# Weight chunks loaded at the pace of the looks, and no products ahead of the first projection

### What is the reference?

```python
q, k, v = (split_heads(x @ W) for W in (Wq, Wk, Wv))
qc, kc = q - q.mean(-1, keepdims=True), k - k.mean(-1, keepdims=True)
scores = (qc @ kc.T + q_var[:, None] * k_var[None, :]) / D
x = layernorm(x + merge(softmax(scores) @ v) @ Wo)
h = silu(tlin(x, w1, s1)) * tlin(x, w2, s2)      # tlin(x, w, s) = x @ w.T * s
h = gelu(tlin(h, h1, sh1))
h = gelu(tlin(h, h2, sh2))
x = layernorm(x + tlin(h, w3, s3))
```

### What was edited?

GpSimd looks at 14 chunks in place of 16, and VectorE at 8 in place of 6. A look no longer follows each load from the third to the eighteenth: look n comes after load `LOAD_AT_LOOK[n]`, which is 2, 3, 4, 6, 7, 9, 10, 12, 13, 15, 16, 18, 19 and 21, so that all 22 loads are issued ahead of the last look. What a look waits for in row units is unchanged: look n waits until 8(2+n)+1 units are done. The 18 products at the head of TensorE's program are gone.

```diff
-WARM_START, WARM_NORM = 18, (12, 4, 3, 1, 5)
+WARM_NORM = (12, 4, 3, 1, 5)
...
-POOL_LOOKS, LOOK_BEHIND, FIRST_LOOK_GROUP = 16, 2, 2
+POOL_LOOKS, FIRST_LOOK_GROUP = 14, 2
+
+
+LOAD_AT_LOOK = [2 + 19 * n // (POOL_LOOKS - 1) for n in range(POOL_LOOKS)]
...
                 load_chunk(m)
                 if m + W_AHEAD < len(chunks):
                     stage_chunk(m + W_AHEAD)
-                if LOOK_BEHIND <= m < LOOK_BEHIND + POOL_LOOKS:
-                    look(m - LOOK_BEHIND)
+                for n in range(POOL_LOOKS):
+                    if m == LOAD_AT_LOOK[n]:
+                        look(n)
...
             pe.wait_ge(warm_set, 1)
-            keep_warm(WARM_START, ring[0])
             units = iter(range(UNITS))
```

### What does the profiler show before the change?

One profiled execution on the slowest core, in us unless ns is written; L12 is line 12 of the kernel. 1 busy time (PEld: TensorE's weight loads), 2 busy tenths in 40 slices (PEclk: granted clock), 3 DMA queues, 4 the chain that ended last, 5 costly groups with the idle time before them and its releaser, 6 DMA issues.

```text
span 357.9 us, 9180 instructions; the slowest of 8 cores (348.7 to 357.9 us)
## 1 busy us (share of the span) xinstructions
PE 326.3 (91%) x3975; PEld 193.9 (54%) x3975; DVE 223.5 (62%) x301; ACT 218.9 (61%) x405; POOL 112.3 (31%) x156
## 2 busy tenths in 40 slices
PE   6999998987989899999999999667969999999994
PEld 3346253543445444454544546432557888888884
DVE  3564998885798898888988887143155721211225
ACT  1585322784878787888878888753865643323343
POOL 4117529123858434553245544710000000000000
PEclk9999999898999999999999999986999999999999
DMA  7555373989979864606433123670000000000001
GB/s 178 183 186 170 115 237 78 218 177 250 208 200 232 238 250 129 215 34 209 154 119 114 29 98 121 133 282 2 2 5 2 0 1 2 0 0 2 0 1 59
DMA packets 17898, 41.44 MB, mean 116 GB/s; under 512 B 3171, under 2 KB 8883, under 8 KB 17855
## 3 DMA queue, kind: packets, MB, share of 16 engines
q0 software_dynamic: 7424, 24.21, 24.1%
q1 hardware_dynamic: 10431, 16.61, 15.9%
HBM read 35.86 MB, written 16.48 MB: 146 GB/s over the span
## 4 chain that ended last, share of the span: by engine, by line
PE 73%; DVE 9%; DMA 6%; issue 5%; ACT 5%; POOL 1%; SPq 0%; ACTq 0%; POOLq 0%
PE ps_row L1062 20%; PE ps_sum L920 13%; PE ps_row L868 13%; PE ps_col L907 11%; DVE part_max L683 6%; PE ps_col L844 4%; PE ps_col L819 3%; ACT probs L585 3%; DMA w_rows<-in_ffn_w 3%; DMA x_in<-in_x_keys 2%; PE ps_col L1062 2%; PE ps_row L819 1%; PE ps_col L893 1%; DMA weights<-w_rows 1%; PE ps_sum L833 1%
## 5 line engine op out<-in xcount | busy, mean ns | idle before, releaser
L683 DVE TENSOR_REDUCE part_max<-ps_row 128x2 f32<-128x1024 f32 x128 | 152.3, 1221 | 23.3 <-PE ps_row L868 20.6
L585 ACT ACTIVATE probs<-ps_col 128x512 f32<-128x512 f32 x256 | 137.3, 598 | 40.7 <-PE ps_col L907 38.5
L907 PE MATMUL ps_col<-Q,K 108*32 108x512 bf16 x1024 | 93.2, 393 | 0.2 <-ACT probs L585 0.2
L868 PE MATMUL ps_row<-K,Q 108*32 108x512 bf16 x1024 | 86.6, 386 | 6.9 <-DVE part_max L683 3.5
L920 PE MATMUL ps_sum<-probs,V 128*17 128x256 f32 (+1 forms) x928 | 85.1, 411 | 4.5 <-ACT probs L585 4.5
L1062 PE MATMUL ps_row<-hid,weights 128*128 128x512 f32 x256 | 59.9, 396 | 0.0
L868 PEld LDWEIGHTS ps_row<-K,Q 108*32 108x32 bf16 x1024 | 33.3, 110 | 40.4 <-DVE part_max L683 12.1
L1062 PEld LDWEIGHTS ps_row<-hid,weights 128*128 128x128 f32 x256 | 48.1, 188 | 11.6
L907 PEld LDWEIGHTS ps_col<-Q,K 108*32 108x32 bf16 x1024 | 33.5, 97 | 32.5 <-ACT probs L585 11.1
L779 DVE TENSOR_TENSOR hid<-raw,hid 128x512 fp32r<-128x512 f32 x24 | 16.5, 690 | 48.5 <-ACT hid L639 48.4
L920 PEld LDWEIGHTS ps_sum<-probs,V 128*17 128x17 f32 x928 | 29.3, 100 | 25.2 <-ACT acc L544 7.2
(11 more groups left out here) (106 smaller groups left out, 259.7 us busy)
## 6 DMA issues: line engine op xcount, KB each, us to landing
weights<-w_rows POOLq DMA_DIRECT2D x22, 512.0 KB, 6.1
w_rows<-in_ffn_h POOLq DMA_DIRECT2D x16, 512.0 KB, 7.5
K<-k_rows SPq DMA_DIRECT2D x15, 216.0 KB
k_rows<-stage SPq DMA_DIRECT2D x8, 384.0 KB, 4.6
w_rows<-in_ffn_w POOLq DMA_DIRECT2D x6, 512.0 KB, 12.7
K<-k_rows SPq DMA_DIRECT2D x15, 144.0 KB
x_in<-in_x_keys SPq DMA_DIRECT2D x4, 512.0 KB, 8.1
K<-k_rows SPq DMA_DIRECT2D x17, 72.0 KB
```

The source lines that it names most:

```text
L585: nc.scalar.activation(probs[g % 2][:, e, :], ps_col[RING_AT[("col", k)] % CRING][:, :], ACT.Exp).then_inc(exp_done, 1)
L683: nc.vector.reduce_max(dst, src, AX_X).then_inc(row_free, 1)
L868: ins = nc.tensor.matmul(ps_row[quarter:quarter + 32, at:at + BANK], Q[p % SLOTS][side][0:ROWS, queries], K[p % SLOTS][side][0:ROWS, c * B ...
L907: ins = nc.tensor.matmul(ps_col[at % CRING][quarter:quarter + 32, :], K[p % SLOTS][side][0:ROWS, tt * P + quarter:tt * P + quarter + 32], ...
```

### How long did it take before?

| what | value |
|---|---|
| three runs | 374.62, 363.0 and 374.45 us, median 374.45 |
| profiled execution | 359.74 us |
| its span on the slowest core (core 7) | 357.9 us |
| spans of the other cores | 348.7 to 357.5 us |
| TensorE matmul busy | 326.3 us (91%) |
| VectorE busy | 223.5 us (62%) |
| ScalarE busy | 218.9 us (61%) |
| GpSimd busy | 112.3 us (31%) |
| chain that ended last | PE 73%, DVE 9%, DMA 6%, issue 5%, ACT 5% |

### What happened to the run time?

New time over old: 0.9704, so faster.

The kernel after takes 0.9704 times what the kernel before takes, 95% interval 0.9637 to 0.977, over ten runs of each: faster by 3.0%. The profiled execution took 351.12 us (359.74 before).

The account below looks back on a forecast made before the run. The prediction took the chain at the end of the attention to run through the late weight chunks. A gain of 6.5 less 2 us at the head, 4.5 to 5 us from 363.0 us, gave 358 us, range 352 to 369 us.

Parts of the forecast that it names:

- the merge: End of the attention, where VectorE's late weight chunks hold up the heads and TensorE's transposes: 6 to 7 us gained.
- The steps that held: End of attention: chunks landed near 220 us, eight looks in 9.8 us ending near 230 us, heads ready before TensorE's transposes.
- The gain: End of the attention: wait and half clock go, ScalarE takes its exponentials earlier; 6 to 7 us counted.
- the wait: End of the attention: TensorE idle from about 238.6 to 243.8 us before its transposes; these 5.2 us would go.
- The half clock: After that idle stretch TensorE runs some four microseconds at clock 0.50; removing this is worth about 2 us.
- The loss at the head: Head of the program: without the 18 products, projections start at half clock for about four microseconds, 2 us lost.
- The sum: Whole kernel: 6.5 less 2, or 4.5 to 5 us gained, from the lowest measured time of 363.0 us.
- The feared way to the other side: Early weight traffic delays key and query loads, slow clock lasts through projections: about 371 us; slower by over 2% 0.07.

### Why was the prediction right at the merge, and what it sized wrong?

**The main cause.** The kernel before issued the copies of its last weight chunks only after GpSimd's last looks, and VectorE stood behind those chunks in its program's order before it made the first half of the heads; TensorE stood behind the heads, 7.2 us (mean of the cores). With the loads spread over the looks, the last one is issued at 205.3 us, where it was issued at 236.5 us before, and the row maxima end at 221.0 us (slowest core of each). From the end of the row maxima to the first product of the FFN the cores took 39.1 us (mean) in place of 50.3 us. The new pacing alone, with the split of looks and the products of before, took the same 39.1 us, and 346.87 and 351.94 us against 359.15 and 359.33 us. Making the heads ahead of VectorE's looks, with the loads left late, brought 7.2 of these 11.2 us, so at least that much was VectorE standing behind its looks. The other 4.0 us are not the late traffic alone: in that run the looks stood ahead of the second half of the heads.

**The steps that held.** I said that the chunks would have landed when VectorE ends its maxima, that eight looks would take 9.8 us, and that the heads would be ready before TensorE asks for them. On the slowest core the last chunk landed at 210.1 us, the eight looks ran from 221.5 to 230.6 us, 9.1 us, and TensorE waited for the heads on no core.

**The gain was sized too small.** I counted 6 to 7 us: 5.2 us of wait and 2 us of half clock. The measured gain of the stage was 11.2 us. The term that failed is the wait, 9.0 us in place of 5.2 us.

- I read the wait for the heads on one core only, the slowest, core 7. It waited 5.2 us there, nearly the least of the eight: they ran from 5.0 to 8.9 us, mean 7.2. Cores 7 and 5, with the two shortest waits, were the slowest because their row maxima ended last, at 219.8 and 220.8 us against a mean of 215.7.
- I left out a second wait which the waits of TensorE showed on every core: 1.1 to 3.2 us, mean 1.8, put down to issue in the middle of a group of products, while the weights were being copied (181 to 251 GB/s from 3 us before the stop to its end). On core 7, the one that I read, it was the 3.2 us. It is gone with the burst.
- The half clock I priced at 2 us, and the price held, though it lasted longer than the four microseconds that I took. From TensorE's first transpose of the heads to the last exponential the kernel before took 13.6 us (mean), 5.4 us of it at half clock; the kernel after took 11.3 us on every core, at full clock. With 42 products put into the stall, one core kept its clock through the wait and took 11.3 us as well. So the half clock cost 2.3 us.

7.2 + 1.8 + 2.3 = 11.3 us. Up to the last exponential the stage gained 11.7 us; 0.5 us of that were lost between the last exponential and the FFN (13.2 against 12.7 us).

**The loss at the head did not show in the time.** I put 2 us on taking away the 18 products, as the projections would then start at the half clock. Without them, and nothing else changed, the kernel took 1.0009 times as long (0.9969 to 1.0049). What failed is the step that the products kept the clock up in the kernel before. There only three of the eight cores ran the first twelve products of the projections in 5.39 us; the other five took 7.1 to 8.4 us, much as without the 18 products (6.8 to 8.3 us), and the slowest core was the one with 8.4 us. Where the clock was kept, about 2 us were saved at the head, as I priced it, and they were not lost behind it: these three cores ended their row maxima at 213.4 us (mean), the other five at 217.0 us. But the time is that of the slowest core, and in the kernel before and in four of the five others with the products the slowest core had not kept its clock (7.0 to 8.4 us).

**The sum.** 4.5 to 5 us net became about 10.6 us (3.0% of 359 us). The sum also started from 363.0 us, the lowest of three times, though the profiled execution of the same kernel had taken 359.74 us; from there it would have given about 355 us. I held "within 2%" for the likeliest and gave "faster by over 2%" 0.27; it came out as the latter, and the median of 350.1 us lies just under the range of 352 to 369 us. The feared way to the other side, weight traffic that delays keys and queries under the attention, hardly showed: the row maxima ended at 216.4 us (mean) with the early loads alone and at 217.4 us with the whole change, against 215.7 us.

### What carries over to other kernels?

Where an engine does housekeeping on data that arrives late, look at what stands behind it in its program's order: moving the arrival earlier, or the dependent work ahead of it, takes away the wait behind. Size such a wait over all cores, not on the slowest, which may be slow for another reason and wait least, and count every stop of the engine in that stretch, those put down to issue too. Price a low clock on cores that did the same work with and without it. And spread bulk copies into a stage that has room: with two looks fewer on GpSimd and the loads still in a burst, 6 us sooner, the stall only moved (4.3 us left, mean of the cores, now on issue).

### What did the runs show of the hardware?

**TensorE can stop for want of nothing that the profile shows, while bulk copies run.** At the end of the attention such stops of 1.1 to 3.2 us stood on every core of the kernel before, and of up to 1.8 to 6.1 us with 14 looks on GpSimd in place of 16 and nothing else changed; with the loads early none stood there, though some of 1.0 to 3.2 us stood earlier in the attention. The timeline of TensorE with the 14 looks alone, slowest core, shows one in the middle of the columns:

```profile
225.80 0.28 PE L939 MATMUL ps_row<-group_sum,acc 128*32 128x17 f32 x8
230.23 0.40 PE L907 MATMUL ps_col<-Q,K 108*32 108x512 bf16 x4 [4.14 <-issue]
```

The DMA queues of this core between 226 and 231 us (packets, MB, share of 16 engines) hold one packet of the queue that the page calls "instruction", among 472 of the weights:

```profile
q0 software_dynamic: 472, 1.69, 88.9%
q8 instruction: 1, 0.02, 2.3%
```

In the trace that packet, of 16,384 bytes, starts at 227.1 us and takes 1.84 us; TensorE goes on at 230.23 us, 1.3 us after its end. In the kernel before, core 7, one ends at 231.2 us and TensorE goes on at 232.72 us; with 42 products put into the stall, one ends at 265.7 us and TensorE goes on at 267.02 us. It is so throughout: in the traces of all eight kernels 124 stops of TensorE of 1 us or more are put down to issue, and each ended 0.9 to 1.6 us after the end of such a packet, of which a core has only 33 or 34 in some 350 us. I read the stops as TensorE waiting for its own instructions; no run changed these packets alone, and the stop at 267.02 us came without a burst. The Trainium skill, in Runtime: NRT & Kernel Launch, section Instruction fetch mechanics, says that the engines are refilled in blocks of 16 KiB over a DMA queue of their own, and that the cost is mostly hidden. The size agrees with the packets here. On the reading above the cost was not hidden under the burst, by up to 6.1 us.

**Products ahead of idle time buy little.** The 18 products of before took 4.02 us, 0.22 us each, while the same products took 0.11 us each in the first norm (0.44 us for four). So they ran at the lower of the two clock levels, although the granted clock is shown as 1.00 there. The Trainium skill, in TensorE: Matmul & The Clock Gate, section What's actually happening, says that the default state is throttled and that activity releases it; the 0.22 us agree. Between the products and the first input TensorE then idled 0.8 to 2.4 us. Only on three of the eight cores (2, 4 and 6) did the first twelve products of the projections then take 5.39 us; on the others they took 7.1 to 8.4 us, much as without the products (6.8 to 8.3 us). In four other kernels with the same products one to five of the eight cores took 5.4 to 5.5 us, some after as long an idle stretch as the others, so on which cores the clock is kept is chance as far as these traces show. Windows of core 3 of the kernel before show the granted clock there:

```profile
6.00:8.00 2.00, 0.65 (x2) 1.00 0.79 246
8.00:10.00 2.00, 2.00 (x4) 0.55 0.96 305
10.00:12.00 2.00, 2.00 (x4) 0.60 1.02 330
```
